# A four-part change to the feed-forward and mLSTM preparation stages of a two-layer transformer kernel

## The edit

Four things change.

- The maximum over the partitions is taken by PE: `top` is multiplied as a broadcast weight by the identity, which leaves all 128 values in a row on each partition of PSUM, and DVE reduces that row. POOL's `partition_all_reduce` is gone. POOL fills `rowW` and `rowX` once the fourth group of the feed-forward input is rounded (`xq_ready`), and DVE instead of POOL sets `round_`.
- The add of the scaled product to `x_sb` goes from POOL to DVE (`residual`); POOL keeps the add of the bias row.
- The gate weights are loaded at the start of the feed-forward block, DVE splits them first thing in the mLSTM block, and PE multiplies the context's 96 gate products before it transposes the queries; 48 products of the queries are left behind. DVE makes the low halves of the expert weights last in the block, no longer ahead of the gates.
- SP stacks only the 16 pieces of high halves of the queries, and starts when these are ready; POOL stacks the 8 pieces of low halves, between its low half of the values and the splitting of `gain`.

```diff
-def stack_parts(eng, dest, halves, order, sem):
+def stack_part(eng, dest, halves, place, part, sem):
     for c in range(GH1):
         for a in range(2):
             row = HW1 * (2 * c + a)
-            for s, part in enumerate(order):
-                at = 64 * a + HW1 * s
-                eng.dma_start(dest[at:at + HW1, c], halves[row:row + HW1, part]).then_inc(sem, 16)
+            at = 64 * a + HW1 * place
+            eng.dma_start(dest[at:at + HW1, c], halves[row:row + HW1, part]).then_inc(sem, 16)
...
 # ffn_phase, sync
-            stack_parts(sp, ahead["kS"], ctxT2, (0, 0, 1), ahead["kS_in"])
+            for k, name in enumerate(("L1_xattn_igate", "L1_xattn_fgate")):
+                    sp.dma_start(gk[:, :, k], T[name + "_kernel"]...).then_inc(w_in, 16)
+                sp.dma_start(gb[:, k], T[name + "_bias"]...).then_inc(w_in, 16)
+            for place, part in enumerate((0, 0, 1)):
+                stack_part(sp, ahead["kS"], ctxT2, place, part, ahead["kS_in"])
 # ffn_phase, gpsimd
-            order.add(nc.gpsimd.memset(round_[:], ROUND))
-            for k in range(2):
-                pool.wait_ge(top_ready, k + 1)
-                order.sync()
-                nc.gpsimd.partition_all_reduce(topall[:, k:k + 1], top[:, k:k + 1], P, RMAX).then_inc(topall_ready, 1)
-                if k == 0:
-                    nc.gpsimd.memset(ahead["rowW"][:], -1.0).then_inc(ahead["rows_set"], 1)
-                    nc.gpsimd.memset(ahead["rowX"][:], 1.0).then_inc(ahead["rows_set"], 1)
+            pool.wait_ge(xq_ready, NT)
+            nc.gpsimd.memset(ahead["rowW"][:], -1.0).then_inc(ahead["rows_set"], 1)
+            nc.gpsimd.memset(ahead["rowX"][:], 1.0).then_inc(ahead["rows_set"], 1)
             pool.wait_ge(row_ready, 1)
             for t in range(NT):
                 nc.gpsimd.tensor_tensor(xs, xs, row2[:, 1]..., ALU.add).then_inc(b2_added, 1)
-            for t in range(NT):
-                pool.wait_ge(b2_added, t + 1)
-                pool.wait_ge(y_ready, t + 1)
-                nc.gpsimd.tensor_tensor(xs, xs, xn[:, TG * t:TG * t + TG], ALU.add).then_inc(y_done, 1)
 # ffn_phase, vector
-                dve.wait_ge(topall_ready, k + 1)
+                dve.wait_ge(top_psum, k + 1)
+                order.then(v.tensor_reduce(topall[:, k:k + 1], psR[:, 0], AX.X, ALU.max))
...
+            order.add(v.memset(round_[:], ROUND))
             layernorm_all(v, steps, 2, order, dve, B - 1, bnst, mv, rstd)
...
+            def residual(t):
+                dve.wait_ge(b2_added, t + 1)
+                dve.wait_ge(y_ready, t + 1)
+                v.tensor_tensor(xs, xs, xn[:, TG * t:TG * t + TG], ALU.add).then_inc(y_done, 1)
...
             scaled(0)
             whole(3)
-            for t in range(NT):
-                if t:
-                    scaled(t)
-                    statistics(t - 1)
+            residual(0)
+            for t in range(1, NT):
+                scaled(t)
+                statistics(t - 1)
+                residual(t)
 # ffn_phase, tensor
+            def widest(k):
+                pe.wait_ge(top_ready, k + 1)
+                mm_(psR[:, 0], top[:, k:k + 1].to_broadcast([P, P]), ident[:], start=True,
+                    stop=True).then_inc(top_psum, 1)
             # widest(0) stands between the transposes of q1 and of q2, widest(1) behind the last L1569
 # mlstm_phase, sync
             sp.wait_ge(qhi_ready, 4)
-            sp.wait_ge(qlo_ready, 4)
-            stack_parts(sp, qS, qT2, (0, 1, 0), qS_in)
+            stack_part(sp, qS, qT2, 0, 0, qS_in)
+            stack_part(sp, qS, qT2, 2, 0, qS_in)
 # mlstm_phase, gpsimd, behind the low half of the values
+            pool.wait_ge(qlo_ready, 4)
+            stack_part(pool, qS, qT2, 1, 1, qS_lo_in)
 # mlstm_phase, vector: gk2 (L1736, L1737) now ahead of layernorm_all,
 # the expert halves (L1743 to L1747) now behind the loop over NSPLIT
 # mlstm_phase, tensor
+            pe.wait_ge(gk_ready, 1)
+            for b in range(B):
+                for s in (1, 2):
+                    gate_products(b, s, ctxT2)
             for t in range(4):
                 ...                                   # transposes of the queries
-            pe.wait_ge(gk_ready, 1)
             pe.wait_ge(qlo_ready, 4)
             for b in range(B):
-                for s, src in enumerate((ctxT2, ctxT2, qT2)):
+                mm = gate_products(b, 0, qT2)
```

More of the change, by code:

```diff
@@ L162, in build @@
                 with ExitStack() as scope:
-                    ffn_phase(nc, sb, scope, x_sb, ctxT2, ident, identb, bnst, mv, rstd, steps, later, ahead)
+                    ffn_phase(nc, T, sb, scope, x_sb, ctxT2, ident, identb, bnst, mv, rstd, steps, later, ahead)
             if stage >= 3:
@@ L1332, in stack_parts, with ffn_phase @@
             row = HW1 * (2 * c + a)
-            for s, part in enumerate(order):
-                at = 64 * a + HW1 * s
-                eng.dma_start(dest[at:at + HW1, c], halves[row:row + HW1, part]).then_inc(sem, 16)
-def ffn_phase(nc, sb, scope, x_sb, ctxT2, ident, identb, bnst, mv, rstd, steps, later, ahead):
+            at = 64 * a + HW1 * place
+            eng.dma_start(dest[at:at + HW1, c], halves[row:row + HW1, part]).then_inc(sem, 16)
+def ffn_phase(nc, T, sb, scope, x_sb, ctxT2, ident, identb, bnst, mv, rstd, steps, later, ahead):
     TG = 4
@@ L1389, in _ @@
         def _(sp):
-            stack_parts(sp, ahead["kS"], ctxT2, (0, 0, 1), ahead["kS_in"])
+            gk, gb, w_in = later["gk"], later["gb"], later["gate_in"]
+            for k, name in enumerate(("L1_xattn_igate", "L1_xattn_fgate")):
+                with nc.allow_non_contiguous_dma(reason="small gate weights, once"):
+                    sp.dma_start(gk[:, :, k], T[name + "_kernel"].rearrange("(s p) h -> p s h", p=P)).then_inc(w_in, 16)
+                sp.dma_start(gb[:, k], T[name + "_bias"].rearrange("(o h) -> o h", o=1)
+                             .to_broadcast([P, H1])).then_inc(w_in, 16)
+            for place, part in enumerate((0, 0, 1)):
+                stack_part(sp, ahead["kS"], ctxT2, place, part, ahead["kS_in"])
         @block.gpsimd
@@ L1728, in _ @@
             order = steps["dve"].on(dve)
+            dve.wait_ge(later["gate_in"], 16 * 4)
+            flat_gk = gk[:].rearrange("p s k h -> p s (k h)")
+            order.then(v.tensor_scalar(gk2[:, 0], flat_gk, W_UP, None, ALU.mult))
+            v.scalar_tensor_tensor(out=gk2[:, 1], in0=flat_gk, scalar=W_UP, in1=gk2[:, 0], op0=ALU.mult,
+                                   op1=ALU.subtract).then_inc(gk_ready, 1)
             layernorm_all(v, steps, 3, order, dve, B - 4, bnst, mv, rstd)
@@ L1733, in _ @@
             order.add(v.memset(ones[:], 1.0))
[L1734 to L1738, removed]
             for t in range(4):
@@ L1742, in _ @@
                                 ALU.subtract).then_inc(qlo_ready, 1)
[L1744 to L1747, removed]
             dve.wait_ge(gate_psum, 1)
@@ L1769, in _ @@
                     order.then(v.tensor_tensor(peak[:], peak[:], peak3[:, part], ALU.subtract))
+            for n, (raw, hi, lo) in enumerate(expert_halves(later)):
+                dve.wait_ge(later["moe_hi"], n + 1)
+                v.scalar_tensor_tensor(out=lo, in0=raw, scalar=W_UP, in1=hi, op0=ALU.mult,
+                                       op1=ALU.subtract).then_inc(later["moe_lo"], 1)
         @block.tensor
@@ L1773, in _, with gate_products @@
             mm_ = nc.tensor.matmul
+            def gate_products(b, s, src):
+                for x_part, w_part in PARTS:
+                    mm = mm_(psI[:, place(b)].rearrange("p k h -> p (k h)"), src[:, x_part, b], gk2[:, w_part, s],
+                             start=(b == 0 and s == 1 and x_part + w_part == 0),
+                             stop=(b == B - 1 and s == 0 and x_part == 1), skip_group_check=True)
+                return mm
+            pe.wait_ge(gk_ready, 1)
+            for b in range(B):
+                for s in (1, 2):
+                    gate_products(b, s, ctxT2)
             for t in range(4):
```

27 lines of the change are left out of this document (14 added, 13 removed).

## The program it belongs to

```
x = x + xattn(layernorm(x), ctx, ctx, boxes, ...)          # attention, 16 heads
x = x + ffn(layernorm(x), w1, b1, w2, b2)                  # quantised feed-forward
x = x + mlstm(layernorm(x), ctx, ctx, igate, fgate, ...)   # 8 heads
x = x + moe(layernorm(x), router, experts, shared)         # 16 experts, top 2
```

```
def quant_act_uint8(x):
    s = max(max(x), 1e-8) / 255          # max over the WHOLE tensor, all 16 sequences
    return clip(round(x / s), 0, 255) * s
ffn:  h = relu(quant_linear(x, w1, b1));  out = quant_linear(h, w2, b2)    # two such maxima
mlstm:  x3 = concat([q, k, v]);  ig = x3 @ igate_kernel + igate_bias;  fg = x3 @ fgate_kernel + fgate_bias
        cs = cumsum(log_sigmoid(fg));  log_D = cs_i - cs_j + ig_j  (j <= i);  D = exp(log_D - rowmax)
        C = (q @ k.T / 4) * D;  h = C / max(|sum C|, exp(-rowmax)) @ v
```

## Where the time went without the edit

| | us |
|---|---|
| median of 3 runs (620.75 to 622.3) | 620.87 |
| the profiled execution | 620.2 |
| its span, first to last instruction | 618.4 |
| attention loop ends, feed-forward block begins | about 345.9 |
| mLSTM preparation block begins | about 399.0 |
| mLSTM loop begins | 433.86 |
| last stage begins | about 507.7 |

### One profiled run, no edit

One profiled execution on the slowest core, in us unless ns is written; L12 is line 12 of the kernel. 1 busy time (PEld: TensorE's weight loads), 2 busy tenths in 40 slices (PEclk: granted clock), 3 DMA queues, 4 the chain that ended last, 5 costly groups with the idle time before them and its releaser, 6 DMA issues. The chain is left out here.

```text
span 618.4 us, 15285 instructions
## 1 busy us (share of the span) xinstructions
PE 465.6 (75%) x5707; PEld 353.5 (57%) x5717; DVE 452.3 (73%) x1020; ACT 380.5 (62%) x705; POOL 217.3 (35%) x202
## 2 busy tenths in 40 slices
PE   6276799999999999999998255250899606599996
PEld 6265677777777787777886223240455403366664
DVE  7975877778687877878777598682344587878886
ACT  4674587788877778877855258232666614555553
POOL 2630623242323423332332221725466552810000
PEclk9668899999999999999999855655555555789998
DMA  9106000000000000000000320024000000000000
GB/s 231 48 1 149 2 3 3 2 1 0 0 0 0 2 2 1 0 0 0 0 2 1 60 44 1 2 45 72 2 1 3 2 0 1 0 2 19 18 17 17
DMA packets 19405, 11.64 MB, mean 19 GB/s; under 512 B 10040, under 2 KB 17296, under 8 KB 19360
## 3 DMA queue, kind: packets, MB, share of 16 engines
q1 hardware_dynamic: 18784, 10.86, 8.1%
q0 software_dynamic: 512, 0.18, 0.1%
q10 hardware_dynamic: 64, 0.00, 0.0%
HBM read 6.64 MB, written 1.05 MB: 12 GB/s over the span
## 5 line engine op out<-in xcount | busy, mean ns | idle before, releaser
L822 POOL TENSOR_TENSOR gprob<-gprob 128x512 f16<-128x512 f32 x64 | 74.8, 1169 | 147.2 <-ACT gprob L1036 146.8
L1036 ACT CAST gprob<-gprob 128x512 f16<-128x512 f32 x64 | 39.7, 621 | 27.3 <-DVE gprob L1131 27.3
L1124 DVE TENSOR_REDUCE negmax<-psM 128x4 bf16<-128x512 f32 x64 | 43.6, 682 | 17.1 <-PE psM L879 17.1
L1131 DVE SCALAR_TENSOR_TENSOR gprob<-psG,prob 128x512 f32<-128x512 f32 x64 | 44.0, 687 | 14.7 <-ACT prob L1070 7.2
L901 PEld LDWEIGHTS psG<-kron,emb 128*128 128x128 f16 x768 | 48.8, 99 | 9.3
L901 PE MATMUL psG<-kron,emb 128*128 128x128 f16 x768 | 53.9, 220 | 0.0
L1913 DVE SCALAR_TENSOR_TENSOR cmat<-psMS,decay 128x512 f32<-128x512 f32 x32 | 20.6, 686 | 40.4 <-ACT decay L1883 27.9
L1816 POOL TENSOR_TENSOR cmat<-cmat 128x512 f16<-128x512 f32 x32 | 36.3, 1156 | 26.1 <-ACT cmat L1888 26.1
L1070 ACT ACTIVATE prob<-psS 128x512 f32<-128x512 f32 x64 | 34.6, 592 | 14.2 <-PE psS L893 14.1
L923 PE MATMUL aux<-woT,attT 128*128 128x128 f32 x256 | 32.8, 281 | 12.3 <-ACT qT L1018 11.5
L1018 ACT ACTIVATE qT<-aux,biasT 128x128 f32<-128x128 f32 x128 | 36.5, 371 | 4.9 <-PE aux L857 4.9
(11 more groups left out here) (361 smaller groups left out, 1244.3 us busy)
## 6 DMA issues: line engine op xcount, KB each, us to landing
kS<-ctxT SPq DMA_DIRECT2D x24, 64.0 KB, 2.3
qS<-qT SPq DMA_DIRECT2D x24, 64.0 KB, 2.3
out_dram<-x_sb SPq DMA_DIRECT2D x4, 256.0 KB, 2.3
raw<-in_L_xattn_Wq_dram SPq DMA_DIRECT2D x1, 512.0 KB, 9.3
raw<-in_L_xattn_Wk_dram SPq DMA_DIRECT2D x1, 512.0 KB, 7.4
raw<-in_L_xattn_Wv_dram SPq DMA_DIRECT2D x1, 512.0 KB, 7.6
raw<-in_L_xattn_Wo_dram SPq DMA_DIRECT2D x1, 512.0 KB, 7.2
w<-in_L_ffn_w_dram SPq DMA_DIRECT2D x2, 256.0 KB, 2.9
```

What stands on the lines that cost most here:

```text
L822: nc.gpsimd.tensor_tensor(gprob2[:, u % 2, 1], gprob[:, u % 2], gprob2[:, u % 2, 0], ALU.subtract).then_inc(gplo_ready, 1)
L1036: nc.scalar.copy(gprob2[:, u % 2, 0], gprob[:, u % 2]).then_inc(gphi_ready, 1)
L1124: v.tensor_reduce(negmax[:, u % 2], psM[u % 2][:], AX.X, ALU.max, negate=True).then_inc(negmax_ready, 1)
L1131: v.scalar_tensor_tensor(out=flat(gprob[:, u % 2]), in0=flat(psG[:]), scalar=1e-6 * G_UP, in1=flat(prob[:, u % 2]), op0=ALU.max, op1=ALU.m ...
```

## Timing with the edit

Run time went down by 1.5%.

The changed kernel takes 611.12 us (median of 4 runs, 608.86 to 612.88), the kernel before 620.81 on the same footing: a ratio of 0.985, 95% interval 0.982 to 0.989: 1.5% less, clear of noise. In a second measurement, further down, it was 0.987 (0.983 to 0.990). The forecast was 612.6. The profiled execution had 608.86 us, with a span of 607.1.

A forecast was written before the change was run, and what follows sets the result against it. Bound by the feed-forward front waiting on POOL twice and SP's DMA queue ending the mLSTM preparation; -9.1 + 0.7 + 2.4 - 2.3 = -8.3 from 620.2 gave 611.9, plus 0.67 for the median: 612.6 us, range 604 to 618.

The forecast's parts named there:

- A: Feed-forward front: first maximum on PE and memsets moved later bring the first rounding earlier, -9.1 us.
- B: Second maximum, now on PE: the second step comes later after `top`, +0.7 us, hidden by nothing.
- C: Feed-forward tail: POOL's earlier bias adds hold DVE's roundings and DVE takes the residual adds, +2.4 us.
- D: mLSTM gates: front costs +0.4 us, gates start about 5.5 earlier; with the block's end -2.3 us.
- E: End of mLSTM preparation: POOL's queue ends last, 3.6 us behind SP; with the gates' reordering -2.3 us.
- Rival 2: Feed-forward: the moved memsets hold the reductions of `hid` too, 7.1 us given back, 619.7 us; chance 0.06.
- Rival 3: mLSTM preparation: each POOL stacking takes 2.3 instead of 0.51 us, slower at 626.9 us; chance 0.06.
- Rival 1: Tail and end of mLSTM preparation: DVE and POOL do not hold each other, 604.6 us; chance 0.20.
- Rival 4: mLSTM loop: clock granted at 2.4 GHz instead of 1.2, about 10 us less, 602 us; chance 0.06.

The follow-up runs named there:

- second measurement: The changed kernel unchanged, timed six times: median 610.88 us, ratio 0.987 to the kernel before; feed-forward block start to mLSTM loop 78.60 us.
- Run 8: Kernel before, only GpSimd's two memsets moved until the whole input is rounded: 617.7 us once; block start to loop 81.4 against 87.95 us.
- run 2: Changed kernel with both maxima over the partitions on GpSimd's all-reduce again: 616.3 us once; block start to loop 80.9 us, +2.4.
- run 5: Changed kernel with the residual adds on GpSimd again, behind its early bias adds: 608.8 us once; tail 20.79 us, -1.44.
- run 6: Changed kernel with all 24 stackings on SyncE: 612.0 us once; statistics to the loop's first matmul 33.62 us, +0.4.
- run 1: Changed kernel with GpSimd's memsets back beside the normalisations: 620.5 us once; block start to first rounding 11.67 instead of 5.38 us.
- run 3: Changed kernel with GpSimd's bias adds waiting until all of `hid` is rounded: 610.6 us once; tail 21.70 us, -0.53.
- run 4: Changed kernel with VectorE's low halves of the expert weights only after `gain` is split: 609.2 us once; statistics to loop 30.26 instead of 33.22 us.
- run 11: Changed kernel, residual on GpSimd, gate weights split earlier, expert halves later, low-half stackings and three `rowX` DMAs on ScalarE: median 606.26 us, ratio 0.980 to kernel before.

## Looking back

### Why the prediction was right, point by point

The sum was -8.3 and the stretches gave -9.48; the time was to be 612.6 and was 611.12. The mechanisms named in A to E are in the traces, but for the way out of the block in E. The sizes of A, B, C, and D with E were off by -0.4, 0.0, -1.1 and +0.4 (the stretch between A and B gave another -0.15), so the sum owes a little of its closeness to signs that cancel.

**A** was -9.1 and came out at -9.45. Its split was 3.1 for the maximum and 6.0 for the memsets. Run 8 gives 6.04 for the memsets alone; the all-reduce, put back alone, costs 4.10 at the front (run 2), 3.4 when taken from the kernel whose memsets are already moved (8.79 to 5.38); the gap between configuration and all-reduce was 6.4 us in run 2 and 5.7 in run 8, which is the difference. TensorE's product took 0.49 us at the first maximum, less than the 0.75 taken, and about 0.8 at the second (granted clock 0.88 over the front's 5.4 us, 0.50 over the tail). Rival 2, the memsets holding the reductions, is refuted by reductions of 0.69 us in every profile.

**B** was +0.7 and is +0.73.

**C** was +2.4 and is +1.28. The mechanism is the one predicted, the bias adds start with `row2` and hold the roundings; the size was 1.1 too large. Of that 0.4 is the holding (4.0 for 4.4), and 0.3 that a residual add is followed by the next instruction after 0.60 us and not 0.68. The remaining 0.4 lies in the kernel before: besides the 4.22 us VectorE lost 0.16 before the third group's statistics and 0.12 behind them, and back-to-back instructions overlap by 0.08, which the idle time doesn't count. What the prediction did not see is which edit the tail pays for. With the residual on GpSimd the tail is 20.67 to 20.95 us with late bias adds (run 8, before) and 20.79 with early ones (run 5); with it on VectorE it is 21.84 and 22.23. So freeing the bias adds came out about even (-0.2 to +0.4), and the residual's move cost 1.2 to 1.4: about all of C.

**D and E** were -2.3 and are -1.90, by two errors that nearly cancel. GpSimd's queue ended 1.3 us earlier than worked out (30.73 behind the statistics, for 430.8 - 398.77 = 32.0), 0.9 of it since the turns with the expert halves cost 2.9 us and not 3.8, the rest in slightly shorter DMA issues. But the block did not end 0.83 us behind it, as it had behind SyncE, but 2.46: the drain. In the kernel before GpSimd drained too, from 429.0 for 2.83 us, under SyncE's cover. That step of the sum, the way from the last queue's end to the loop, was taken from the wrong queue. The new bound was rightly named: GpSimd, not SyncE. D's cost at the front, +0.4 to +0.8, was 0.77 (normalisations 3.06 us behind the statistics, before 2.29). No run puts the old order of the gates back; run 6, with all stackings on SyncE, leaves 1.5 of the 1.9 us to that order and to the earlier start of the stacking, and how they share it is open. Rival 3 fell with 0.50 us for a stacking. Rival 1 needs VectorE and GpSimd not to meet; runs 1, 3 and 4 show them meeting in all three places. Rival 4 fell too, the loop's granted clock stayed at 0.50.

Outside the sum the prediction said that the last stage stays as it is. It took 0.6 us less in the first profile and 0.3 less in the second; in the first, the clock granted in its first 32 us was 0.71 for 0.66. No run separates that from chance.

### What to carry to other kernels

In these traces GpSimd's memsets left VectorE's reductions from SBUF alone (0.69 us), and its adds left alone the statistics (0.86 for a group of four) and two-input instructions with one input in PSUM (0.67). GpSimd's instructions held `tensor_scalar` from SBUF to SBUF (a pair took 2.90 for 0.88), casts (0.41 for 0.23, run 6) and instructions with two SBUF inputs (1.73 for 0.67). So put GpSimd's work beside the first three. When an engine is freed, work out where its next work now falls and whom it meets there: here the freed bias adds held the roundings for 4.0 us, and the tail gained nothing by their coming earlier. Test each part of a change alone: the residual's move cost 1.2 to 1.4 us in either order. A second DMA queue was worth 0.4 us on GpSimd, which had other work there, and 1.2 more on ScalarE, which had none (runs 6 and 11). Where a block ends with GpSimd's DMAs, its drain belongs to the bill.

### What the runs showed of the hardware

- GpSimd's program ended 2.1 us behind its last DMA issue in the changed kernel and 3.0 in run 11, SyncE's and ScalarE's 0.4 to 0.5 behind theirs.
- Adds and roundings took turns. With the two memsets, one after the other, it went either way: in the kernel before one normalisation stood behind both, for 6.6 us; in run 1 two got through between them and the third stood behind the second memset for 3.6.
- The same program reached the feed-forward block at 344.7 in one execution and 350.3 in another. Between 40 and 60 us, in the attention stage, the granted clock was 0.96 in the first and 0.77 in the second; from 100 us on it was 1.00 in both. These are the two profiles' lines (length, busy PE, PEld, DVE, ACT, POOL, clock, DMA, GB/s):

```profile
40.00:60.00 20.00, 14.63 (x157) 11.48 (x157) 12.71 (x20) 11.34 (x26) 1.81 (x2) 0.96 0.44 99
```
```profile
40.00:60.00 20.00, 15.57 (x143) 13.02 (x143) 11.23 (x18) 10.10 (x23) 0.77 (x1) 0.77 0.44 97
```

TensorE did more work in that window at the higher clock (157 matmuls for 143). That the clock is the cause of the 5.6 us is likely and not shown: no run set it. Whatever its cause, this spread is why effects of one or two us had to be read from stretches and not from totals.
